# The down product of a mixture-of-experts stage in split parts, with another order of TensorE's turn

## What was changed

The down product is computed as three fp32r products. For each block, ScalarE copies the expert's down weights (128 x 1024) as high part into wd_parts and VectorE writes the low part beside it; the turned product gu_T is split in the same way. TensorE multiplies the high part of gu_T with both weight parts side by side (512 columns, so the two results lie in two halves of a bank) and the low part with the high weights (256 columns, added to the first half). The result is scaled in two halves, ScalarE first, then VectorE, which adds its half; this is now a pipeline stage of its own (n_y), one step later. On TensorE the turn of x moves from behind the up product to behind the gate product. The high part of x is now copied by ScalarE.

```diff
@@ -48,7 +48,7 @@
-LATE_WORDS = XBUF * ROW + 4 * D + 4 * FF
+LATE_WORDS = XBUF * ROW + 4 * D + 4 * FF + 2 * D + 4 * 2 * D
 MID_WORDS = NE * 2 * FF + LATE_WORDS
 PARTS = 4
 PAD_HALF = NE // 2
@@ -198,8 +198,10 @@
         wg_low, wu_low = sb("wg_low", [P, NE * 2 * FF], F32R), sb("wu_low", [P, NE * 2 * FF], F32R)
         wg_high = sb("wg_high", [P, NE * 2 * FF], F32R)
         wu_high = sb("wu_high", [P, NE * 2 * FF], F32R)
-        gu_T, ysb = sb("gu_T", [P, 4, P]), sb("ysb", [P, 2, D])
+        gu_T = sb("gu_T", [P, 2, 4, P], F32R)
         wd_all = sb("wd_all", [P, NE * 4 * D])
+        wd_parts = sb("wd_parts", [P, 4, 2, D], F32R)
+        ysb = sb("ysb", [P, 2, D])
         xb_T = sb("xb_T", [P, 2, 2, 2, P], F32R)
         xb = sb("xb", [P, XBUF, ROW])
         silu, gu = sb("silu", [P, 2, FF]), sb("gu", [P, 2, FF])
@@ -381,10 +383,11 @@
         ps_y = ps_job
         tables_ready, pads_in, tail_zeroed = sem("tables_ready"), sem("pads_in"), sem("tail_zeroed")
         ends_ready = sem("ends_ready")
-        f_w = sem("f_w")
+        f_w, f_wrow = sem("f_w"), event("f_wrow")
         pads_made = sem("pads_made")
         xb_in, added = transfer("xb_in", 1, XBUF), transfer("added", 1, XBUF)
         f_tx, f_g, f_u, f_tg, f_y = (event(f"f_{n}") for n in ("tx", "g", "u", "tg", "y"))
+        f_guL, f_y0, f_wh, f_wl = (event(f"f_{n}") for n in ("guL", "y0", "wh", "wl"))
         f_xh, f_xT, f_silu, f_gu, f_guT, f_out = (event(f"f_{n}") for n in ("xh", "xT", "silu", "gu", "guT", "out"))
 
         SETUP_LOADS = [(probs[:, 0:2].rearrange("p a c t -> p (a c t)"), gate_weights), (small_sb[:], small),
@@ -917,19 +920,39 @@
                 row = act.value_load(at_i[0:1, e:e + 1], min_val=0, max_val=SORTED - P)
                 act.dma_start(sorted_rows[bass.ds(row, P), :], pad_rows[:]).then_inc(pads_in, 16)
 
-            def ffn(n_g, n_t):
-                if n_t.there:
-                    act.wait_ge(f_tg.sem, f_tg.of(n_t))
-                    if n_t.has(1):
-                        act.wait_ge(f_y.sem, f_y.of(n_t.back(1)))
-                    act.copy(gu_T[:].rearrange("p a t -> p (a t)"), ps_tg).then_inc(f_guT.sem, 1)
+            def ffn(n_x, n_g, n_d, n_y):
+                if n_y.there:
+                    act.wait_ge(f_y.sem, f_y.of(n_y))
+                    act.wait_ge(f_wrow.sem, f_wrow.of(n_y))
+                    if n_y.has(2):
+                        act.wait_ge(added.sems[n_y.back(2).par], added.of(n_y.back(2)))
+                    act.activation(ysb[:, n_y.par % 2], ps_y[n_y.par % 2][:, 0:D], ACT.Copy, scale=wrow[:, 0:1]
+                                   ).then_inc(f_y0.sem, 1)
+                if n_d.there:
+                    column = act.value_load(exp_tab[0:1, bass.ds(n_d.index, 1)], min_val=0, max_val=(NE - 1) * 2 * FF)
+                    if n_d.i is None and n_d.offset == 0:
+
+                        act.wait_ge(down_w_in, 16 * PARTS)
+                    if n_d.has(1):
+                        act.wait_ge(f_y.sem, f_y.of(n_d.back(1)))
+                    act.copy(wd_parts[:, :, 0], wd_all[:, bass.ds(column, 2 * FF)].rearrange("p (k d) -> p k d", k=4)
+                             ).then_inc(f_wh.sem, 1)
                 if n_g.there:
                     act.wait_ge(f_g.sem, f_g.of(n_g))
                     if n_g.has(2):
                         act.wait_ge(f_gu.sem, f_gu.of(n_g.back(2)))
                     act.activation(silu[:, n_g.par % 2], ps_g[n_g.par % 2], ACT.Silu).then_inc(f_silu.sem, 1)
-
-            ffn_steps(act, ffn, 0, 1)
+                if n_x.there:
+                    act.wait_ge(f_tx.sem, f_tx.of(n_x))
+                    if n_x.has(2):
+                        act.wait_ge(f_u.sem, f_u.of(n_x.back(2)))
+                    act.copy(xb_T[:, n_x.par % 2, 0].rearrange("p c t -> p (c t)"), ps_tx[:, 0:2 * P]).then_inc(f_xh.sem, 1)
+                if n_d.there:
+                    act.wait_ge(f_tg.sem, f_tg.of(n_d))
+                    act.copy(gu_T[:, 0].rearrange("p a t -> p (a t)"), ps_tg).then_inc(f_guT.sem, 1)
+
+            act.wait_ge(tables_ready, 3)
+            ffn_steps(act, ffn, 0, 1, 2, 3)
 
         @block.vector
         def _(v):
@@ -1258,17 +1281,26 @@
             v.tensor_copy(blk_e[:], ps_job[0][:, NBLK:2 * NBLK]).then_inc(tables_ready, 1)
             up_low(1)
             up_low(2)
-            def ffn(n_x, n_g, n_d):
+            def ffn(n_x, n_g, n_d, n_y):
+                if n_y.there:
+                    v.wait_ge(f_y0.sem, f_y0.of(n_y))
+                    v.scalar_tensor_tensor(out=ysb[:, n_y.par % 2], in0=ps_y[n_y.par % 2][:, D:2 * D], scalar=wrow[:, 0:1],
+                                           in1=ysb[:, n_y.par % 2], op0=ALU.mult, op1=ALU.add).then_inc(f_out.sem, 1)
+                if n_d.there:
+                    column = v.value_load(exp_tab[0:1, bass.ds(n_d.index, 1)], min_val=0, max_val=(NE - 1) * 2 * FF)
+                    v.wait_ge(f_wh.sem, f_wh.of(n_d))
+                    tt(wd_parts[:, :, 1], wd_all[:, bass.ds(column, 2 * FF)].rearrange("p (k d) -> p k d", k=4),
+                       wd_parts[:, :, 0].bitcast(F32), ALU.subtract).then_inc(f_wl.sem, 1)
                 if n_x.there:
-                    v.wait_ge(f_tx.sem, f_tx.of(n_x))
-                    if n_x.has(2):
-                        v.wait_ge(f_u.sem, f_u.of(n_x.back(2)))
+                    v.wait_ge(f_xh.sem, f_xh.of(n_x))
                     high, low = (xb_T[:, n_x.par % 2, part].rearrange("p c t -> p (c t)") for part in range(2))
-                    v.tensor_copy(high, ps_tx[:, 0:2 * P]).then_inc(f_xh.sem, 1)
-                    v.wait_ge(f_xh.sem, f_xh.of(n_x))
                     tt(low, ps_tx[:, 0:2 * P], high.bitcast(F32), ALU.subtract).then_inc(f_xT.sem, 1)
                     if n_x.i is None and n_x.offset == 0:
                         up_low(3)
+                if n_d.there:
+                    v.wait_ge(f_guT.sem, f_guT.of(n_d))
+                    tt(gu_T[:, 1].rearrange("p a t -> p (a t)"), ps_tg,
+                       gu_T[:, 0].rearrange("p a t -> p (a t)").bitcast(F32), ALU.subtract).then_inc(f_guL.sem, 1)
                 if n_g.there:
                     v.wait_ge(f_silu.sem, f_silu.of(n_g))
                     v.wait_ge(f_u.sem, f_u.of(n_g))
@@ -1282,18 +1314,11 @@
                     v.scalar_tensor_tensor(out=wsel[:], in0=iota_e, scalar=blk_e[:, bass.ds(n_d.index, 1)],
                                            in1=xb[:, n_d.par, ROW_W:ROW_W + NE], op0=ALU.is_equal, op1=ALU.mult
                                            ).then_inc(f_w, 1)
-                    v.wait_ge(f_w, n_d.index * 2 + 1)
-                    v.tensor_reduce(wrow[:, 0:1], wsel[:], AX.X, ALU.add).then_inc(f_w, 1)
-                    v.wait_ge(f_w, n_d.index * 2 + 2)
-                    v.wait_ge(f_y.sem, f_y.of(n_d))
-
-                    if n_d.has(2):
-                        v.wait_ge(added.sems[n_d.back(2).par], added.of(n_d.back(2)))
-                    v.tensor_scalar(ysb[:, n_d.par % 2], ps_y[n_d.par % 2][:, 0:D], wrow[:, 0:1],
-                                                 None, ALU.mult).then_inc(f_out.sem, 1)
+                    v.wait_ge(f_w, n_d.index + 1)
+                    v.tensor_reduce(wrow[:, 0:1], wsel[:], AX.X, ALU.add).then_inc(f_wrow.sem, 1)
 
             v.wait_ge(tables_ready, 3)
-            ffn_steps(v, ffn, 0, 1, 2)
+            ffn_steps(v, ffn, 0, 1, 2, 3)
 
         @block.tensor
         def _(pe_):
@@ -1505,20 +1530,9 @@
             ).then_inc(table_made, 1)
             pe_.wait_ge(tables_ready, 3)
 
-            def expert_of(n):
-                return pe_.value_load(exp_tab[0:1, bass.ds(n.index, 1)], min_val=0, max_val=(NE - 1) * 2 * FF)
-
-            loaded = {}
-
             def ffn(n_x, n_g, n_d):
-                if n_d.there:
-                    down_at = loaded.get(n_d.par) if n_d.par != XBUF - 2 else None
-                    if down_at is None:
-                        down_at = expert_of(n_d)
                 if n_g.there:
-                    gate_at = expert_of(n_g)
-                    loaded[n_g.par] = gate_at
-                if n_g.there:
+                    at = pe_.value_load(exp_tab[0:1, bass.ds(n_g.index, 1)], min_val=0, max_val=(NE - 1) * 2 * FF)
                     if n_g.i is None and n_g.offset == 0:
 
                         pe_.wait_ge(high_made, PARTS)
@@ -1526,32 +1540,13 @@
                     pe_.wait_ge(f_xT.sem, f_xT.of(n_g))
                     if n_g.has(2):
                         pe_.wait_ge(f_silu.sem, f_silu.of(n_g.back(2)))
-                    if n_g.has(2):
                         pe_.wait_ge(f_gu.sem, f_gu.of(n_g.back(2)))
                     for k in range(2):
                         for n, (part, w) in enumerate(((0, wg_high), (0, wg_low), (1, wg_high))):
                             last = pe_.matmul(ps_g[n_g.par % 2], xb_T[:, n_g.par % 2, part, k],
-                                              w[:, bass.ds(gate_at + k * FF, FF)],
```

(66 more changed lines are left out.)

## What the kernel has to compute

```python
def _L0_ffn_ref(hidden_states, gate_w, gate_proj_w, up_proj_w, down_proj_w):
    x = hidden_states.reshape(-1, h)           # 8192 tokens of 256
    probs = jax.nn.softmax(x @ gate_w, axis=-1)
    topk_w, topk_idx = jax.lax.top_k(probs, K) # 2 of 8 experts
    topk_w = topk_w / jnp.sum(topk_w, axis=-1, keepdims=True)
    combine = jnp.zeros((T, E)).at[jnp.arange(T)[:, None], topk_idx].add(topk_w)
    out = jnp.zeros_like(x)
    for e in range(E):
        g = jax.nn.silu(x @ gate_proj_w[e])    # 256 -> 512
        u = x @ up_proj_w[e]                   # 256 -> 512
        y = g * u @ down_proj_w[e]             # 512 -> 256
        out = out + y * combine[:, e:e + 1]
...
x = x + _L0_ffn_ref(...)
```

## Where the time went without the edit

| | |
|---|---|
| time, median of 3 runs | 1937.95 us (1935.07 to 1957.09) |
| profiled execution | 1937.04 us, span 1935.1 us |
| PE busy | 1687.5 us (87%) |
| DVE busy | 1232.5 us (64%) |
| ACT busy | 940.1 us (49%) |
| POOL busy | 949.7 us (49%) |
| granted TensorE clock, mean | 0.951 |
| PE, DVE, ACT busy in 1300 to 1500 us | 194.90, 82.38, 40.54 us of 200 |

### Profiler output for the unedited kernel

One profiled execution on the slowest core, in us unless ns is written; L12 is line 12 of the kernel. 1 busy time (PEld: TensorE's weight loads), 2 busy tenths in 40 slices (PEclk: granted clock), 3 DMA queues, 4 the chain that ended last, 5 costly groups with the idle time before them and its releaser, 6 DMA issues.

```text
span 1935.1 us, 38092 instructions
## 1 busy us (share of the span) xinstructions
PE 1687.5 (87%) x10530; PEld 1284.9 (66%) x10531; DVE 1232.5 (64%) x2778; ACT 940.1 (49%) x1538; POOL 949.7 (49%) x844
## 2 busy tenths in 40 slices
PE   3789788998988898889898845999999999999998
PEld 2456566666666666666665633777777778777776
DVE  3567688888888888888888765444444444444443
ACT  2357577776767686777776762222112122222221
POOL 4364666767676676767675432222222222222222
PEclk8789899999999999999999976999999999999999
DMA  5535536353544545463635314333333333333332
GB/s 161 115 91 149 118 94 139 92 131 86 132 99 112 119 108 123 98 133 94 137 91 130 133 38 147 50 50 50 50 50 50 50 48 51 50 50 50 50 50 42
DMA packets 138334, 174.73 MB, mean 90 GB/s; under 512 B 15024, under 2 KB 125872, under 8 KB 130224
## 3 DMA queue, kind: packets, MB, share of 16 engines
q1 hardware_dynamic: 111984, 137.93, 30.0%
q0 software_dynamic: 25728, 35.67, 10.8%
q10 hardware_dynamic: 576, 0.56, 0.1%
HBM read 102.98 MB, written 70.59 MB: 90 GB/s over the span
## 4 chain that ended last, share of the span: by engine, by line
PE 42%; DMA 17%; issue 11%; ACT 10%; SPq 8%; DVE 5%; POOL 1%; ACTq 0%; POOLq 0%; DVEq 0%
DMA scores_mem<-q_parts 14%; PE ps_job L1570 11%; PE ps_st L1533 9%; PE ps_st L1551 9%; SPq L494 4%; PE ps_sm L1542 3%; PE ps_sm L1385 3%; PE ps_job L1350 2%; ACT att_mem L739 2%; PE ps_sm L1560 2%; DMA out_rows<-ysb,xb 2%; DVE stage_mem L939 2%; PE ps_st L1368 1%; ACT stage_mem L768 1%; PE ps_job L1396 1%
## 5 line engine op out<-in xcount | busy, mean ns | idle before, releaser
L699 POOL DMA_INDIRECT out_rows<-ysb,xb x136 | 212.1, 1559 | 537.9 <-DVE ysb L1292 510.3
L969 DVE TENSOR_REDUCE mx<-ps_sm 128x2 f32<-128x512 f32 x512 | 332.3, 680 | 124.5 <-PE ps_sm L1385 123.4
L925 ACT COPY gu_T<-ps_sm 128x512 f32<-128x512 f32 x136 | 79.9, 587 | 585.3 <-PE ps_sm L1542 585.3
L1267 DVE CAST xb_T<-ps_sm 128x256 fp32r<-128x256 f32 x136 | 57.7, 424 | 421.4 <-PE ps_sm L1560 421.4
L739 ACT ACTIVATE att_mem<-ps_st 128x1024 f32<-128x1024 f32 x256 | 262.5, 1039 | 88.8 <-PE ps_st L1368 88.1
L1385 PE MATMUL ps_sm<-scores_mem 96*128 96x256 bf16 x1024 | 194.2, 295 | 120.9 <-DMA scores_mem<-q_parts 100.5
L1570 PE MATMUL ps_job<-wd_all,gu_T 128*128 x1088 | 257.2, 379 | 0.8 <-ACT gu_T L925 0.8
L1533 PE MATMUL ps_st<-wg_high,xb_T 128*128 x544 | 215.2, 436 | 20.1 <-issue 17.7
L1385 PEld LDWEIGHTS ps_sm<-scores_mem 96*128 96x128 bf16 x1024 | 90.7, 102 | 202.8 <-issue 71.7
L1570 PEld LDWEIGHTS ps_job<-wd_all,gu_T 128*128 128x128 f32 x1088 | 196.0, 190 | 22.1 <-issue 1.0
L594 POOL TENSOR_TENSOR mid_mem<-stage_mem 128x512 f32<-128x512 f32 x64 | 81.0, 1265 | 257.1 <-ACT stage_mem L726 253.0
(11 more groups left out here) (155 smaller groups left out, 3282.4 us busy)
## 6 DMA issues: line engine op xcount, KB each, us to landing
scores_mem<-k_parts SPq DMA_DIRECT2D x192, 128.0 KB, 5.4
xb<-sorted_rows SPq DMA_DIRECT2D x136, 136.0 KB, 2.1
k_parts<-stage_mem SPq DMA_DIRECT2D x32, 384.0 KB, 2.8
q_parts<-stage_mem SPq DMA_DIRECT2D x32, 384.0 KB, 2.8
scores_mem<-q_parts SPq DMA_DIRECT2D x32, 384.0 KB, 8.0
stage_mem<-in_xT SPq DMA_DIRECT2D x32, 256.0 KB, 4.0
scores_mem<-q_parts SPq DMA_DIRECT2D x32, 256.0 KB, 8.7
mid_mem<-in_xT SPq DMA_DIRECT2D x32, 256.0 KB, 4.9
```

The lines of the kernel that those rows point to most:

```text
L699: pool.indirect_dma_start(out=out, out_offset=bass.IndirectOffsetOnAxis(ap=xb[:, n.par, ROW_ID:ROW_ID + 1].bitcast(U32), axis=0), in_=ysb[ ...
L969: v.tensor_reduce(mx[:, :, h], ps_sm[h % 2][:], AX.X, ALU.max).then_inc(v_max.sem, 1)
```

## Measured

New time over old: 1.0607, so slower.

The changed kernel takes 2059.12 us, median of 4 runs (2051.07 to 2067.53); the kernel before took 1936.78 us beside it. The ratio is 1.0607, 95% interval 1.0525 to 1.0689: slower. Ratios here are estimated from the single runs, so they are not quite those of the two medians.

A forecast was written before the change was run, and what follows sets the result against it. The prediction took the loop through scatter and load to bound the expert stage: 8.76 + 0.25 + 3.20 = 12.2 us for two blocks, 6.1 a block against 5.4, so 136 times 0.7 is 95 us more: 2033 us, range 1990 to 2075.

The forecast's parts named there:

- The loop through memory binds as much as TensorE: Expert stage: a slot of xb reloads only after its scatter lands; SyncE waits 455.8 us, in all 111 blocks of the stretch.
- One round of two blocks grows from 10.48 to 12.2 us: Scatter-and-load loop: 8.76 us, plus 0.25 for later ysb, plus 3.20 behind the turn instead of 1.73; 6.1 us a block.
- The down product gets 0.35 us shorter: TensorE's down product: four 512-column passes and four of half width, 0.92 + 0.46 = 1.38 us.
- The splits on ScalarE and VectorE, about 1 us each for 1,024 columns, do not bind: ScalarE and VectorE: the splits run in the slack of the round through scatter and load and should not bind.
- Other side: 1880 us if the load lands early enough: Alternative: TensorE's sum with its loads of the expert number, about 4.95 us a block, decides; kernel ends near 1880 us.
- 95 us in all: Expert stage's total loss: 136 blocks times 0.7 us, from 5.4 to 6.1 us a block.

## Review

### Why the prediction was right, and where its sum was off

The forecast was 2033 us, between 1990 and 2075; measured were 2059.12 us, against 1936.78 before. The main cause: TensorE's turn of x was moved ahead of the other turn and the up product, which now stand in a loop that was already nearly as long as TensorE's work. The loop goes from a block's down product over the scaled result, the scatter into the output and the load of the rows four blocks later (the slot of xb is free only when the scatter that reads its row numbers has landed) to the turn of those rows, and through the rest of that step to the next down product but one. Moving the turn alone, in the kernel before, took 2034.55 us, a ratio of 1.0452 to the kernel before (1947.01 us beside it), of the whole change's 1.0607. Putting the turn back in the changed kernel, with ScalarE's and VectorE's splits reordered to suit, took 1935.5 us, 0.9936. Leaving the turn early but letting the load start without the scatter took 1930.36 us, 0.9900; no turn waited for a load any more, where in the changed kernel TensorE stood 134.7 us for it.

- *The loop through memory binds as much as TensorE.* Nearly right. In 1300 to 1900 us of the kernel before the turn's weight loads waited 14.1 us in 41 of 111 blocks for the load; after, 126.2 us in 94 of 97. Some slack was there: moving the turn alone put the other turn and the up product, 1.82 us, into the round, and two blocks took 12.14 us instead of 10.82 (twice 5.41), so about 0.5 us a round had been free, an estimate from these figures.
- *One round of two blocks grows from 10.48 to 12.2 us.* Right in mechanism, a little short in size. Measured in the changed kernel, the turn starts at 1605.09, 1617.61 and 1629.91 us: 12.52 and 12.30. In the first of these rounds the end of the result came 1.02 us after the down product (forecast 0.73 + 0.25), from there to the turn 7.82 us (forecast 7.58), and from the turn's start to the end of the down product 3.68 (forecast 0.38 + 3.20).
- *The down product gets 0.35 us shorter.* Right: 1.74 us before, 0.92 + 0.49 = 1.41 after. The plain product is 4 matmuls of 256 columns in 1.74 us, the split one takes three products' worth of the passes that cost 0.23 us for 512 columns in the gate product. The Trainium skill, page "FP8 and Floating Point Precision", section TensorE Precision Notes, says that true FP32 takes four passes through the array. By that rule, and if each fp32r product is one pass, three products should take 3/4 of 1.74, 1.30 us as an estimate; the trace agrees in size, with 1.41.
- *The splits on ScalarE and VectorE, about 1 us each for 1,024 columns, do not bind.* Right for the changed kernel, where the load binds; the weights' splits took 1.05 us on ScalarE and 1.24 us on VectorE. With the turn put back, the gate product waited for the low part of x in 41 of 113 blocks, 14.2 us in all; so they stood close behind.
- *Other side: 1880 us if the load lands early enough.* Its price was wrong. With the load freed from the scatter the kernel took 1930.36 us, 5.26 us a block where 4.95 were forecast. A product that is 0.33 us shorter left only 0.15 us a block (5.41 to 5.26). About 0.10 us a block went into pauses ahead of the gate product, for which the profile shows no releaser: 27.2 us in 114 blocks, against 15.1 us in 111 before. Somewhat more went into the gate product itself, which in the chain of work of 1300 to 1900 us took 1.59 us in the mean, against 1.46 before, where most took 1.38 to 1.42. The forecast's 4.95 comes out with a gate product of 1.39 us and the 0.14 us a block of pauses of the kernel before. Why both grow, no run shows.
- *95 us in all.* The profiled executions differ by 121.9 us (2058.9 and 1937.04). From first to last scatter the stage grew by 840.9 - 728.2 = 112.7 us, so 0.83 us a block instead of 0.7; the other 9 us lie ahead of the stage, whose first gate product starts at 1198.3 instead of 1189.2 us. These 9 us are in instructions that the change leaves alone, and no run took them apart: with the early turn alone the first scatter came 4.3 us later than before, with the turn put back 15.7 and with the slot freed early 17.5 us later. What makes them stays open; executions of the kernel before by itself lie as far apart (1935.07 to 1957.09 us).

The whole change's rest over the early turn alone, 1.0607 against 1.0452, is in part the result's second half: from the end of the down product to the end of the result 1.02 us, against 0.57 us where only the turn was moved, while the shorter down product gives 0.33 us back in the same round. That is 0.12 us of the some 0.3 us by which a round is longer in the changed kernel (the stage 840.9 us from first to last scatter, 819.4 with the turn moved alone). That part is read from the traces, not shown by a run of its own.

The scatter is the longest single piece of the loop: in the chains shown it took 3.7 to 3.85 us from issue to landing, the load 2.1 us, on SyncE's queue. The Trainium skill, page "DMA: Bandwidth & Descriptors", section Anatomy of one DMA — SWDGE (gpsimd) path, gives for a DMA issued from GpSimd a fit of 2.0 us and bytes over 436e3, which makes an estimate of 2.3 us for the scatter's 131,072 bytes; the section does not speak of a DMA that adds to rows by number, and the measurement decides.

### What to carry to other kernels

Before an operation that waits for a buffer is moved earlier in an engine's turn, follow the buffer once around: last reader, release, load, first reader, and what stands between the first reader and the next release. Whatever is put behind the wait is added to that round, and a round over two blocks costs half of it in every block, less the slack that the round had (here 1.82 us put in with the turn alone, and 0.65 us a block lost). Where a slow reader holds a large buffer for the sake of a few words (here row numbers of 128 x 1), copy those words and free the buffer: one VectorE copy of 0.145 us a block took the turn's wait away altogether. The Trainium skill says in "DMA: Bandwidth & Descriptors", section Rules for kernel authors, to issue a DMA early and wait for it late; here the early issue was what the scatter forbade, and with the copy SyncE issued it as soon as VectorE had read the row numbers and the rows' weights, and the turn's waits for it were gone.

### What was not expected of the hardware

Four fp32r passes of 256 columns followed each other in 0.47 to 0.49 us, 0.12 us each, half of the 0.23 us of 512 columns, although the weight load ahead of each is listed with 0.19 us, 0.76 us for four in a row: those loads overlapped one another and the matmuls, so the narrower pass did not pay for them.
